# Two of three probability units turned by VectorE in 32x32 blocks and transfers inside SBUF, row sums from ScalarE accumulators

## The edit

Units 0 and 1 are no longer transposed by TensorE. VectorE transposes each 32x32 block of them in SBUF (`turn_blocks`), one instruction a head, and sixteen transfers a unit, each from 32 partitions to 32 partitions, put the blocks where a whole transpose would have them (`exchange`). The transfers stand in SyncE's program among the loads and stores that were there. Unit 2 is turned as before, through three banks. The products with the values all move to the first two slots of the next group: unit 0 in slot 0, units 2 and 1 in slot 1. GpSimd's tree of adds is gone, and each exponential gives its row sum by `accum_out`, of which VectorE takes the reciprocal. Each probability buffer is single now, one shared by units 0 and 1 and one for unit 2. The fills are shared out anew. The output bias passes through DRAM once instead of staying in a buffer of its own.

```diff
-        probs = sb("probs", [P, 2, HG, S])
-        turned = sb("turned", [P, 2, HG, S])
+
+
+        probs_wide = sb("probs_wide", [P, HG, S])
+        probs_last = sb("probs_last", [P, HG, 3 * P])
+        probs = (probs_wide, probs_wide, probs_last)
+        halfway = [sb(f"halfway{u}", [P, Q, HG, NT - u, P // Q]) for u in range(2)]
+        turned = [sb(f"turned{u}", [P, Q, HG, NT - u, P // Q]) for u in range(2)]
+        turned_last = turned[0][:, :, :, :, :].rearrange("p i h k c -> p (i h k c)").rearrange("p (j n) -> p j n", j=HG)
         shift = sb("shift", [P, 2, HG, 2])
 
-        fold = sb("fold", [P, HG, NT, P])
-        den = sb("den", [P, HG, NT])
+        den = sb("den", [P, 2, HG, NT])
         rden = sb("rden", [P, HG, NT])
         xbuf = sb("xbuf", [P, NT, D])
         xres = kept.xres
         attn = sb("attn", [P, S])
...
-        def turns(u):
-
-            return 3 if u == LAST_UNIT else HG
-
-        def blocks(u, j):
-
-            if u < LAST_UNIT:
-                return [(j, kt * P) for kt in range(NT - u)]
+        TURNS = 3
+        EXCHANGES = 16 * Q * Q
+
+        def blocks(j):
+
             return [(2 * j, 0), (2 * j, P), (2 * j + 1, 0), (2 * j + 1, P)] if j < 2 else [(h, 2 * P) for h in range(HG)]
 
 
...
-        SHARES = (2, 1)
+
+        SHARES = ((2, 1), (3, 1), (4, 3))
...
-            whole = UNITS * sum(SHARES)
-            lo = u * sum(SHARES) + half * SHARES[0]
-            hi = lo + SHARES[half]
+            whole = sum(sum(x) for x in SHARES)
+            lo = sum(sum(x) for x in SHARES[:u]) + half * SHARES[u][0]
+            hi = lo + SHARES[u][half]
...
+            def exchange(grp, u):
+
+                sp.wait_ge(blocked, (2 * grp + u + 1) * HG)
+                if grp and u == 0:
+                    sp.wait_ge(weighed, grp)
+                if grp and u == 1:
+                    sp.wait_ge(av_done, grp)
+                w = P // Q
+                for d in range(Q):
+                    for i in (0, 2, 1, 3):
+                        j = (i + d) % Q
+                        sp.dma_start(turned[u][j * w:(j + 1) * w, i, :, :, :].rearrange("p h k c -> p (h k c)"),
+                                     halfway[u][i * w:(i + 1) * w, j, :, :, :].rearrange("p h k c -> p (h k c)")).then_inc(exchanged[u], 16)
...
+                for g in range(NG):
+                    grp = b * NG + g
+                    if g == 0 and kind != "last":
+                        if kind == "first":
+                            sp.wait_ge(*is_ready(None, "ahead", ("x", NT - 1)))
+                        else:
...
+                            wait_apart(sp, ident_made, 1, av_done, b * NG)
...
-            def fold_unit(b, g, u):
-
-                n, grp, par = b * SLOTS + g * UNITS + u, b * NG + g, (g * UNITS + u) % 2
-                wait_apart(pool, const_step, CONSTS, exp_done, n * HG + HG)
-                if u == 0 and not (isinstance(grp, int) and grp == 0):
-                    wait_apart(pool, const_step, CONSTS, den_done, grp)
-                half, quarter = P // 2, P // 4
-                if u == 0:
-                    add(fold[:, :, 0:2, :].rearrange("p h t c -> p h (t c)"), probs[:, par, :, 0:2 * P], probs[:, par, :, 2 * P:S], folded)
-                    pool.wait_ge(folded, n + 1)
-                    add(fold[:, :, 3, :], fold[:, :, 0, :], fold[:, :, 1, :], folds)
-                elif u == 1:
-                    add(fold[:, :, 2, :], probs[:, par, :, 0:P], probs[:, par, :, P:2 * P], folds)
-                    pool.wait_ge(folds, grp * FOLDS + 2)
...
+            def exps(b, kind, slot, heads):
+                (g, u), par = divmod(slot, UNITS), slot % 2
+                n, grp = b * SLOTS + slot, b * NG + g
                 for h in heads:
-                    if h == 0 and not (isinstance(n, int) and n < 2):
-                        act.wait_ge(folded, n - 1)
+                    if h == 0 and u < 2 and n:
+                        act.wait_ge(blocked, (2 * grp + u) * HG)
+                    if h == 0 and u == 2 and grp:
+                        act.wait_ge(*is_ready(b, kind, ("t", slot - 2, TURNS - 1)))
                     act.wait_ge(shifted, n * HG + h + 1)
                     for i, (qt, c0, c1) in enumerate(tiles_of(u)):
-                        done = nc.scalar.activation(probs[:, par, h, c0:c1], score_ps[:, h, c0:c1], ACT.Exp, scale=-1.0,
-                                                    bias=shift[:, par, h, i:i + 1])
+                        done = nc.scalar.activation(probs[u][:, h, c0:c1], score_ps[:, h, c0:c1], ACT.Exp, scale=-1.0,
+                                                    bias=shift[:, par, h, i:i + 1], accum_out=den[:, g % 2, h, qt:qt + 1])
...
+            def turn_blocks(b, g, u):
+
+                grp = b * NG + g
+                if grp:
+                    dve.wait_ge(exchanged[u], grp * EXCHANGES)
+                for h in range(HG):
+                    dve.wait_ge(exp_done, (b * SLOTS + g * UNITS + u) * HG + h + 1)
+                    nc.vector.transpose(halfway[u][:, :, h, :, :].rearrange("p j k c -> p k j c"),
+                                        probs[u][:, h, 0:(NT - u) * P].rearrange("p (k j c) -> p k j c", j=Q, c=P // Q)).then_inc(blocked, 1)
...
             def reciprocals(n):
 
-                wait_apart(dve, ident_made, 1, folds, n * FOLDS)
-                nc.vector.tensor_reduce(den[:, :, :], fold[:, :, :, 0:P // 4], AXIS_X, ALU.add).then_inc(den_done, 1)
-                dve.wait_ge(den_done, n)
-                nc.vector.reciprocal(rden[:, :, :], den[:, :, :]).then_inc(recip_done, 1)
+                dve.wait_ge(exp_done, n * UNITS * HG)
+                if n > 1:
+                    dve.wait_ge(rden_spread, n - 1)
+                nc.vector.reciprocal(rden[:, :, :], den[:, (n - 1) % 2, :, :]).then_inc(recip_done, 1)
...
                         turned_out(b, kind, slot, banks - 1)
+                    if u == 0 and begun:
+                        reciprocals(grp)
+                    if u < 2:
+                        turn_blocks(b, g, u)
                     empty(g, u, 1)
...
             def turn(b, kind, slot, j):
                 ps = claim(b, kind, ("t", slot, j))
-                for n, (h, col) in enumerate(blocks((slot - 1) % UNITS, j)):
-                    done = nc.tensor.transpose(ps[:, n * P:(n + 1) * P], probs[:, (slot - 1) % 2, h, col:col + P], ident[:, :])
+                for n, (h, col) in enumerate(blocks(j)):
+                    done = nc.tensor.transpose(ps[:, n * P:(n + 1) * P], probs_last[:, h, col:col + P], ident[:, :])
                 done.then_inc(ready[bank_of(kind, ("t", slot, j))], 1)
 
-            def weigh(g, u, par, half):
-
+            def weigh(grp, u, half):
+
+                g = grp % NG
+                if u < 2:
+                    pe.wait_ge(exchanged[u], (grp + 1) * EXCHANGES)
                 for qt, c0, _ in tiles_of(u):
                     for kt in range(qt + 1):
                         for h in range(HG):
-                            j = [j for j in range(turns(u)) if (h, c0 + kt * P) in blocks(u, j)][0]
-                            n = blocks(u, j).index((h, c0 + kt * P))
-                            done = nc.tensor.matmul(out_ps[h * HD:(h + 1) * HD, qt * P:(qt + 1) * P],
-                                                    vc[:, half, kt, g * P + h * HD:g * P + (h + 1) * HD],
-                                                    turned[:, par, j, n * P:(n + 1) * P], start=(kt == 0), stop=(kt == qt))
+                            out = out_ps[h * HD:(h + 1) * HD, qt * P:(qt + 1) * P]
+                            values = vc[:, half, kt, g * P + h * HD:g * P + (h + 1) * HD]
+                            if u < 2:
+                                done = nc.tensor.matmul(out.rearrange("p (i c) -> p i c", i=Q), values, turned[u][:, :, h, kt, :],
+                                                        start=(kt == 0), stop=(kt == qt))
+                            else:
+                                j = [j for j in range(TURNS) if (h, c0 + kt * P) in blocks(j)][0]
+                                n = blocks(j).index((h, c0 + kt * P))
+                                done = nc.tensor.matmul(out, values, turned_last[:, j, n * P:(n + 1) * P], start=(kt == 0), stop=(kt == qt))
                 return done
...
-                                    pe.wait_ge(*had_left(b, kind, ("t", SLOTS - 1, j)))
-                        else:
-                            wait_left(b, kind, [("t", slot - 1, j) for j in range(turned_in(kind, slot - 1))])
-                        if u == 2 and grp_begun(kind, g):
-                            pe.wait_ge(attn_scaled, grp)
-                        if kind == "first" and slot == 2:
+
+                    of = half if g else 1 - half
+                    if u == 0 and grp_begun(kind, g):
+                        if grp > 1:
+                            pe.wait_ge(attn_scaled, grp - 1)
+                        if kind == "first" and g == 1:
```

(143 more changed lines are left out.)

21 lines of the change are left out of this document (1 added, 20 removed).

## What the kernel has to compute

```python
qh = _split_heads(_layernorm(x) @ Wq.T + bq)
kh = _split_heads(ctx @ Wk.T + bk)
vh = _split_heads(ctx @ Wv.T + bv)
scores = einsum('bhqd,bhkd->bhqk', qh, kh) / sqrt(HEAD_DIM)
scores = where(causal, scores, -inf)
attn = softmax(scores)                       # exp, divided by the row sum
out = einsum('bhqk,bhkd->bhqd', attn, vh)    # needs attn with the keys on the partitions
x = x + merge_heads(out) @ Wo.T + bo
x = x + (gelu(_layernorm(x) @ U1 @ V1 + b1) @ U2 @ V2 + b2)
```

## Where the time went without the edit

| | before |
|---|---|
| median of 3 runs | 1052.78 us |
| the profiled execution, its own time | 1050.95 us |
| its span in the trace | 1049.1 us |
| TensorE busy | 1012.8 us, 97% of the span |
| TensorE weight loads busy | 778.5 us, 74% |
| VectorE busy | 626.6 us, 60% |
| ScalarE busy | 682.4 us, 65% |
| GpSimd busy | 460.8 us, 44% |
| granted TensorE clock, mean | 0.999 of full speed |
| transfers, mean | 80 GB/s |

### Profiler output for the unedited kernel

The page is one execution under the profiler, slowest core; times in us unless marked ns, Lnnn a source line. Parts: engine busy times, 40 slices in busy tenths (PEclk is TensorE's granted clock), DMA queues, the critical chain, the costliest instruction groups (busy, mean ns, idle before and its releaser), DMA issues. The chain is left out here.

```text
span 1049.1 us, 21029 instructions
## 1 busy us (share of the span) xinstructions
PE 1012.8 (97%) x8101; PEld 778.5 (74%) x8101; DVE 626.6 (60%) x1722; ACT 682.4 (65%) x1363; POOL 460.8 (44%) x388
## 2 busy tenths in 40 slices
PE   5999999999999999999999999999988999999998
PEld 5776777777777777777777777777776777777776
DVE  4546556556556655665665466545785767676654
ACT  4557566666766666576667666665755667777675
POOL 1254655556565556556655655565741001100100
PEclk9999999999999999999999999999999999999999
DMA  8101221221113022111302212023328257645346
GB/s 281 41 1 41 65 58 41 81 42 52 72 46 77 31 92 41 52 71 42 81 22 101 41 42 82 2 41 122 102 42 200 84 118 161 155 128 119 87 99 136
DMA packets 46374, 83.68 MB, mean 80 GB/s; under 512 B 6082, under 2 KB 6594, under 8 KB 46147
## 3 DMA queue, kind: packets, MB, share of 16 engines
q1 hardware_dynamic: 37826, 65.56, 20.2%
q0 software_dynamic: 8448, 16.78, 10.1%
HBM read 57.16 MB, written 16.78 MB: 70 GB/s over the span
## 5 line engine op out<-in xcount | busy, mean ns | idle before, releaser
L710 DVE CUSTOM_DVE_ANT_0 score_ps<-score_ps,causal_add 128x128 f32<-128x128 f32 (+3 forms) x512 | 233.9, 524 | 92.0 <-PE score_ps L969 91.5
L569 ACT ACTIVATE turned<-ring 128x512 f32<-128x512 f32 (+1 forms) x256 | 135.3, 568 | 209.7 <-PE ring L976 209.7
L486 POOL TENSOR_TENSOR fold<-probs 128x1024 f32<-128x1024 f32 (+1 forms) x126 | 178.9, 1430 | 191.3 <-ACT probs L579 191.3
L579 ACT ACTIVATE probs<-score_ps,shift 128x128 f32<-128x128 f32 (+3 forms) x512 | 234.2, 552 | 2.2 <-DVE shift L710 2.2
L976 PE MATMUL ring<-ident,probs 128*128 128x128 f32 x1280 | 181.9, 278 | 6.2 <-DVE xnT L695 3.9
L976 PEld LDWEIGHTS ring<-ident,probs 128*128 128x128 f32 x1280 | 141.7, 140 | 43.5 <-issue 19.4
L486 POOL TENSOR_TENSOR fold<-fold 128x512 f32<-128x512 f32 (+1 forms) x94 | 138.1, 1469 | 7.0
L701 DVE COPY turned<-ring 128x512 f32<-128x512 f32 (+1 forms) x96 | 62.0, 646 | 116.2 <-PE ring L976 114.4
L1264 DVE TENSOR_TENSOR hT<-gelu,hT 128x512 fp32r<-128x512 f32 x128 | 87.9, 689 | 70.1 <-ACT hT L1251 69.9
L1244 ACT ACTIVATE gelu<-psf,b1c 128x512 f32<-128x512 f32 x128 | 88.2, 689 | 48.8 <-PE psf L1385 44.9
L1394 PE MATMUL psf<-hT,wkT 128*128 128x512 f32 x384 | 108.6, 398 | 2.3 <-DVE hT L1264 1.8
(11 more groups left out here) (126 smaller groups left out, 1375.7 us busy)
## 6 DMA issues: line engine op xcount, KB each, us to landing
xbuf<-in_x_dram SPq DMA_DIRECT2D x8, 1024.0 KB, 5.4
vc<-in_ctx_dram SPq DMA_DIRECT2D x8, 1024.0 KB, 5.3
xres<-bo_all SPq DMA_DIRECT2D x8, 1024.0 KB, 4.7
xres<-in_x_dram POOLq DMA_DIRECT2D x8, 1024.0 KB, 9.2
x_scratch<-xres SPq DMA_DIRECT2D x32, 256.0 KB, 2.0
vc<-x_scratch SPq DMA_DIRECT2D x32, 256.0 KB, 8.2
y<-in_L_ffn_b_dram SPq DMA_DIRECT2D x8, 1024.0 KB, 9.8
y<-x_scratch POOLq DMA_DIRECT2D x8, 1024.0 KB, 9.3
```

The lines of the kernel that those rows point to most:

```text
L486: pool.tensor_tensor(out, in0, in1, ALU.add).then_inc(done, 1)
L569: nc.scalar.activation(turned[:, (slot - 1) % 2, j, 0:width], bank(kind, ("t", slot, j))[:, 0:width], ACT.Copy).then_inc(leaves(kind, ("t" ...
L579: done = nc.scalar.activation(probs[:, par, h, c0:c1], score_ps[:, h, c0:c1], ACT.Exp, scale=-1.0, bias=shift[:, par, h, i:i + 1])
L710: done = nc.vector.tensor_tensor_reduce(out=score_ps[:, h, c0:c1], in0=score_ps[:, h, c0:c1], in1=causal_add[:, S - (c1 - c0):S], scale=1. ...
```

## Measured

Change in run time: +6.0%.

The kernel after took 1115.82 us (median of 4 runs, 1114.35 to 1117.3) against 1052.8 us before: a ratio of 1.0603, 95% interval 1.0581 to 1.0625. It is slower by 63 us. The profiled span went from 1049.1 to 1115.4 us, by 66.3 us.

The account below looks back on a forecast made before the run. TensorE was taken to bound the attention part. From 1052.8 us, 127 for removed transposes was subtracted and 30 for slots held by other engines added, about 956, stated as 960 us, range 930 to 1015.

Parts of the forecast that it names:

- the price of one transfer's issue: SyncE's queue: 32 more transfers a group at 0.37 us each, as for a free-running load, take 12 us and are hidden.
- the rival: SyncE's queue: at 0.93 us an issue, 30 us a group hold up the products, near 1330 us; slower given 0.14.
- What TensorE was relieved of: Attention on TensorE: 896 of 1280 transposes go, worth 127 us or 4.0 us a group, nearly all on the path.
- slots held by the other engines: Slot 0 may be held by VectorE and ScalarE: 0.5 to 1.5 us a group given back, about 30 us.
- The length of a group: Attention part, about 30 to 715 us: one of its 32 groups takes about 21.4 us before the change.
- The prices of the new work on the other engines: Per group: VectorE's eight block transposes 5.1 us; ScalarE's sixteen accumulator reads at 142 ns; totals 15.4 and about 13 us.

## Afterwards

### Why the prediction was wrong

The forecast was 960 us (930 to 1015), with 84% for faster. The kernel took 1115.82 us, 6% slower than before.

The main cause is the issue of the exchange's transfers on SyncE's queue. Each takes 0.59 us to issue at the median and 0.656 us on the mean, and there are 32 for each of 32 groups: 21.0 us a group, and 672 us for the 1024. The queue was full: in the 775 us of the loop over groups it issued for 681 us, waited for other engines 53 us (19 of them once, at the start), and the rest is mostly the 0.05 us from one issue to the next. TensorE stood 102 us waiting for exchanged blocks, 78 us in that loop and 24 us behind the last scores. Two runs separate the number of transfers from their bytes. With the same bytes in a quarter of the transfers (without the exchange between partitions) the kernel took 986.99 us, and the wait for transfers was 3.1 us. With the same number of transfers and half the bytes it took 1105.89 us, and the wait was 95.9 us. The first of them also sends nothing across partitions; but with the exchange kept whole, moving eight of each group's 32 issues to GpSimd brought 1051.69 us, and moving another eight in their place 1017.09 us.

Point by point:

- **The step that failed: the price of one transfer's issue.** The prediction took 0.37 us, from one large load, so 12 us a group and hidden; it named 0.93 us, from reloads in a row, as the strongest way to a slower kernel, at about 1330 us. It chose the small figure because the new transfers are small. That was the fault: size hardly matters. An issue took 0.591 us with 64 and 48 KB, 0.591 with half of that, and 0.602 with 256 and 192 KB. The two figures it chose between already spoke against size, since the 0.37 us belong to a load of 1 MB and the 0.93 us to reloads of 256 KB. So did the first four issues of the trace before, 1 MB each:

```profile
0.73 0.44 SPq L392 DMA_DIRECT2D xbuf<-in_x_dram  x1
1.23 0.49 SPq L392 DMA_DIRECT2D vc<-in_ctx_dram  x1
1.77 0.50 SPq L389 DMA_DIRECT2D probs<-in_L_xattn_Wq_dram  x1
2.31 0.83 SPq L389 DMA_DIRECT2D probs<-in_L_xattn_Wk_dram  x1
```

  The direction of the rival was right, its size was not: it gave 30 us a group, and the measured issues came to 21.0. With the gaps, the loads and the waits a group took 24.5 us (774.8 us over 31.67 groups).
- **Some issues are long, and why stays open.** Of the 1024 issues 83 took over 0.7 us, 120 us together, one of them 7.7 us. With half the bytes there were still 79, 108 us together. They fall more often where the DMA engines are busy with large loads (71% against 49%), but no run takes those loads away.
- **A dependence was missed.** Unit 0's transfers can begin only when unit 2's products have read the buffer both use. Even with the queue relieved, sixteen issues, 2 us of landing and a slot's work stand in a row. When GpSimd issued eight of unit 1's transfers the kernel took 1051.69 us; when it issued eight of unit 0's, 1017.09 us, with as many issues on each queue.
- **A cost at the end was missed.** The last group has nothing behind which its transfers can hide. Between the last scores and the first product of the feed-forward part there were 31.3 us before and 57.6 after, which is 26 of the 66 us of longer span. TensorE waited 23.8 us there for transfers. With a quarter of the transfers the stretch took 33.7 us. The other 38 us came in the loop over groups, and about 2 us at the start.
- **The clock was not foreseen.** The mean granted clock went from 0.999 to 0.942 where TensorE had gaps. Between 812 and 824 us there is no product, and the clock (the number before the last two) falls to 0.50, which is the 1.2 GHz level:

```profile
812.00:818.00 6.00, 0.00 (x0) 0.00 (x0) 1.65 (x3) 1.96 (x9) 2.59 (x2) 0.69 0.93 199
818.00:824.00 6.00, 0.00 (x0) 0.00 (x0) 1.56 (x7) 0.00 (x0) 1.28 (x2) 0.50 1.02 224
```

  TensorE's busy time for the same products is 950.7 us against 910.6 us in the run with a quarter of the transfers (clock 0.994). These 40 us of longer products go with the waits and are part of what the queue cost: with 56.5 us of waits TensorE was busy 929.3 us, with 28.8 us 915.4 us. The Trainium skill ("TensorE: Matmul & The Clock Gate", in "Part 1: The HAM clock gate") describes a throttled default that activity releases. This trace agrees, with 0.50 in the idle stretch and 1.00 in the busy one ahead of it.
- **What TensorE was relieved of was over-sized.** The rows of the transposes did fall, by 119 us in the kernel after (181.9 to 62.9) and 127 us with a quarter of the transfers (to 55.0), as forecast. But the rows of pipelined products overlap (TensorE's rows of before add up to about 1159 us, its busy time is 1012.8), and the engine's whole busy time fell only 102.2 us (1012.8 to 910.6, with a quarter of the transfers). Its idle time rose by 37.8 us, where 30 had been given back for slots held by the other engines. Their difference, 64.4 us, is what the change brought where the queue didn't limit, without the exchange between partitions; 97 us had been forecast.
- **The length of a group was read wrongly.** The prediction had attention end at 715 us (about 720 in the description of the kernel before) and 21.4 us a group. The scores run to 768.1 us, so it is 23.3 us a group before (736.7 us over 31.67 groups). The sum was made for the whole kernel and hardly hangs on it.
- **The prices of the new work on the other engines held but for one.** The block transposes kept VectorE busy 140.4 us, 4.4 us a group, where 5.1 had been estimated (one took 0.665 us for 512 columns and 0.544 for 384). An accumulator read on ScalarE took 0.21 us, half as much again as the 0.142 taken from VectorE. ScalarE's whole busy time fell from 682.4 to 645.1 us, and neither it nor VectorE (62%) limited the kernel after.

The Trainium skill ("DMA: Bandwidth & Descriptors", in "Issuing engines are not separate DMA queues") says that issuing from several engines only saves the sequencer's time for the start, "which is usually small relative to the DMA itself". That time is what was saved here, but it was not small: 0.59 us of issue stands beside 2.0 us to landing, the landings overlap and the issues do not, and moving eight of 32 issues to GpSimd's queue was worth 64 us.

### What to carry to other kernels

When a change splits a movement into many transfers, price the queue first: number of issues times the time of one, whatever their size, against the period of the loop. For copies inside SBUF like these that was about 0.65 us; take it from rows of the same kind where there are any, since in the same kernel the stores of 256 KB to DRAM issued in 0.33 and 0.45 us at the median. Price the issues again along every stretch in which a batch of issues must follow one event and precede another. If it doesn't fit, use fewer and larger transfers, or share the issues among queues, beginning with those that stand in a serial loop. Look also at the last pass, which has nothing to hide the batch behind, and at what gaps on TensorE do to its clock.

### What the runs showed of the hardware that was not expected

- The issue of a transfer on SyncE's queue took 0.591 us at the median with 48 and 64 KB, 0.591 us with 24 and 32 KB, and 0.602 us with 192 and 256 KB, from 32 partitions in the first two and from 128 in the last.
- GpSimd issued eight transfers of 48 KB in 4.0 us, 0.50 us each, beside SyncE's own issues, and its 256 issues took 0.526 us on the mean, against 0.650 for SyncE's 768 in the same run:

```profile
302.37 4.00 POOL L521 DMA_DIRECT2D turned<-halfway  x8
```
